# The diagonal's separate piece joined into the four pieces there by GpSimd, and its value product dropped

### Which function is being tuned?

```python
# x is (1, 2048, 128), 16 heads of dimension 8
Q, K, V = (x @ Wq), (x @ Wk), (x @ Wv)              # split into heads
r = sinusoid_rel_pos(S, dk)
term1 = einsum('bhqd,bhkd->bhqk', Q, K)
term2 = einsum('bhqd,kd->bhqk', Q, r)
term3 = einsum('hd,bhkd->bhk', u, K)[:, :, None, :]
term4 = einsum('hd,kd->hk', v, r)[None, :, None, :]
# rel_shift: pad by one column, view as (L + 1, S), take rows 1..S: a row reads its own
# query's values up to the diagonal, then a 0, then those of the next query
scores = (term1 + term3 + rel_shift(term2 + term4)) / sqrt(dk)
out = einsum('bhqk,bhkd->bqhd', softmax(scores), V) @ Wo + bo
x = layernorm(x + out)
gate, up = fp4_linear(x, w_gate), fp4_linear(x, w_up)     # 128 -> 352, blockwise FP4
x = layernorm(x + fp4_linear(silu(gate) * up, w_down))
```

### What was edited?

The separate diagonal piece becomes the first of a unit's 17 score pieces. GpSimd spreads its weights into a buffer of its own (`spread`, the same multiply as before), and once the four pieces on the diagonal have been through ScalarE it adds that buffer to the block of 128 columns that each of the four has there (`join`, in place, one instruction over four buffers). The value products are then 16 to a unit, and the four on the diagonal wait for `join`. The value products are still issued seven pieces behind, now counted in pieces that have one. `xqT` shares its buffer with `xq`.

```diff
@@ -372,7 +372,8 @@
     shift_kept = sem("shift_kept")
     piece_ready = sem("piece_ready")
     piece_taken = sem("piece_taken")
-    masked = sem("masked")
+    spread_out = sem("spread_out")
+    joined = sem("joined")
     pv_done = sem("pv_done")
     pv_free = sem("pv_free")
     own_in = sem("own_in")
@@ -515,8 +516,8 @@
 
     def values_by(n):
 
-        due = n - LAG
-        start = PIECES * GROUP * (due // (PIECES * GROUP))
+        due = T * (n // PIECES) + max(n % PIECES - 1, 0) - LAG
+        start = T * GROUP * (due // (T * GROUP))
         return max(start, due - 2) if due - start < 4 else due
 
     with ExitStack() as att:
@@ -527,6 +528,7 @@
         extra = sb("extra", [128, 2, 128], F32, att)
         ex = sb("ex", [128, 2, 128], F32, att)
         own = sb("own_sb", [128, 128], F32, att)
+        wide_ex = sb("wide_ex", [128, QB], F32, att)
         neg = sb("neg", [128, UNITS, TILES], F32, att)
         nhl = sb("nhl", [128, UNITS, 2, TILES], BF16, att)
         shT = sb("shT", [2 * TILES, 2, 128], BF16, att)
@@ -546,7 +548,7 @@
         y1 = shared[:, 1536:2048]
         x1 = sb("x1", [128, TILES * C], F32, att)
         xq = sb("xq", [128, TILES * C], F32, att)
-        xqT = sb("xqT", [128, TILES * C], F32, att)
+        xqT = xq
         y2 = sb("y2", [128, TILES * C], F32, att)
         yo = sb("yo", [128, TILES * C], F32, att)
         top = sb("top", [128, 2, 72], F32, att)
@@ -757,15 +759,15 @@
 
                 def scores(n):
 
-                    u, p = divmod(n, PIECES)
+                    u, p = n // PIECES, n % PIECES - 1
                     r, i0 = u % STACKS, QB * (u // H)
-                    if p == 0:
+                    if p < 0:
                         pe.wait_ge(shift_in[r], 32 * (u // STACKS + 1))
                     m = ring["score", n]
                     if m >= 3:
                         pe.wait_ge(piece_taken, m - 2)
                     o = piece(m)
-                    if p < T:
+                    if p >= 0:
 
                         cut = [min(max(128 * p + 32 * g - i0, 0), QB) for g in range(4)]
                         for v in (1, 0):
@@ -800,20 +802,19 @@
 
                 def values(n):
 
-                    u, p = divmod(n, PIECES)
+                    u, p = divmod(n, T)
                     g = n % ETS
-                    pe.wait_ge(piece_taken, ring["score", n] + 1)
-                    if p == T:
-                        pe.wait_ge(masked, u + 1)
+                    pe.wait_ge(piece_taken, ring["score", PIECES * u + 1 + p] + 1)
+                    if p // TILES == u // H:
+                        pe.wait_ge(joined, u + 1)
                     if p == 0:
                         pe.wait_ge(v_staged, u + 1)
                         if u % GROUP == 0 and u > 0:
                             pe.wait_ge(pv_free, u // GROUP)
                     out_cols = slice(128 * (u % GROUP), 128 * (u % GROUP) + 128)
                     for x in range(TILES):
-                        jb = p if p < T else TILES * (u // H) + x
-                        ins = pe.matmul(pv_bank[32 * x:32 * x + 32, out_cols], vst[:, u % 3, jb, :],
-                                        et[:, g, 128 * x:128 * x + 128], start=(p == 0), stop=(p == T),
+                        ins = pe.matmul(pv_bank[32 * x:32 * x + 32, out_cols], vst[:, u % 3, p, :],
+                                        et[:, g, 128 * x:128 * x + 128], start=(p == 0), stop=(p == T - 1),
                                         skip_group_check=True)
                     ins.then_inc(pv_done, 1)
 
@@ -891,10 +892,10 @@
                         if scored < due:
                             scores(scored)
                             scored += 1
-                        while valued < min(values_by(scored), scored):
+                        while valued < values_by(scored):
                             values(valued)
                             valued += 1
-                while valued < PIECES * UNITS:
+                while valued < T * UNITS:
                     values(valued)
                     valued += 1
                 for key, b in LAST:
@@ -950,15 +951,16 @@
                 def exps(n):
                     m = ring["score", n]
                     act.wait_ge(piece_ready, m + 1)
-                    if n % PIECES == T:
-                        if n // PIECES >= 2:
-                            act.wait_ge(masked, n // PIECES - 1)
-                        act.activation(ex[:, n // PIECES % 2, :], piece(m)[:, 0:128], ACT.Exp, scale=SCALE) \
-                            .then_inc(piece_taken, 1)
+                    u, p = n // PIECES, n % PIECES - 1
+                    if p < 0:
+                        if u >= 2:
+                            act.wait_ge(spread_out, u - 1)
+                        act.activation(ex[:, u % 2, :], piece(m)[:, 0:128], ACT.Exp, scale=SCALE).then_inc(piece_taken, 1)
                         return
-                    if n >= ETS:
-                        act.wait_ge(pv_done, n - ETS + 1)
-                    act.activation(et[:, n % ETS, :], piece(m), ACT.Exp, scale=SCALE).then_inc(piece_taken, 1)
+                    k = T * u + p
+                    if k >= ETS:
+                        act.wait_ge(pv_done, k - ETS + 1)
+                    act.activation(et[:, k % ETS, :], piece(m), ACT.Exp, scale=SCALE).then_inc(piece_taken, 1)
 
                 def copy_shift(u):
                     m = ring["shift", u]
@@ -975,7 +977,7 @@
                     act.copy(extra[:, u % 2, :], piece(m)[:, 0:128]).then_inc(piece_taken, 1)
 
                 def take_values(k):
-                    act.wait_ge(pv_done, PIECES * GROUP * (k + 1))
+                    act.wait_ge(pv_done, T * GROUP * (k + 1))
                     at = GROUP * (k % (H // GROUP))
                     act.copy(o_raw[:, GROUP * k // H % 2, at:at + GROUP, :].rearrange("p h c -> p (h c)"), pv_bank) \
                         .then_inc(pv_free, 1)
@@ -1049,7 +1051,7 @@
                         while scored < pieces_by(u, i):
                             exps(scored)
                             scored += 1
-                            late = scored - LAG - 1
+                            late = scored - LAG - 2
                             if late > 0 and late % (PIECES * GROUP) == 0:
                                 take_values(late // (PIECES * GROUP) - 1)
                 take_values(UNITS // GROUP - 1)
@@ -1332,7 +1334,7 @@
 
                 def stage(u):
                     if u >= 3:
-                        pool.wait_ge(pv_done, PIECES * (u - 2))
+                        pool.wait_ge(pv_done, T * (u - 2))
                     at = (u % H) * DK
                     pool.tensor_copy(vst[:, u % 3, :, 0:DK], natv[:, :, 0, at:at + DK]).then_inc(v_staged, 1)
 
@@ -1347,17 +1349,26 @@
                     pool.tensor_tensor(nshift[:, u % H, at], nhl[:, u, 0, :], nhl[:, u, 1, :], ALU.add) \
                         .then_inc(shift_kept, 1)
 
-                def mask(u):
-
-                    n = PIECES * u + T
-                    pool.wait_ge(piece_taken, ring["score", n] + 1)
-                    if n >= ETS:
-                        pool.wait_ge(pv_done, n - ETS + 1)
-                    pool.tensor_tensor(et[:, n % ETS, :].rearrange("p (n g c) -> p n g c", n=TILES, g=4),
+                def spread(u):
+
+                    pool.wait_ge(piece_taken, ring["score", PIECES * u] + 1)
+                    if u > 0:
+                        pool.wait_ge(joined, u)
+                    pool.tensor_tensor(wide_ex[:].rearrange("p (n g c) -> p n g c", n=TILES, g=4),
                                        ex[:, u % 2, :].rearrange("p (n o c) -> p n o c", n=TILES, o=1)
                                        .to_broadcast([128, TILES, 4, 32]),
                                        own[:].rearrange("p (o g c) -> p o g c", o=1, g=4)
-                                       .to_broadcast([128, TILES, 4, 32]), ALU.mult).then_inc(masked, 1)
+                                       .to_broadcast([128, TILES, 4, 32]), ALU.mult).then_inc(spread_out, 1)
+
+                def join(u):
+
+                    b = u // H
+                    slot0 = (T * u + TILES * b) % ETS
+                    pool.wait_ge(piece_taken, ring["score", PIECES * u + TILES * b + TILES] + 1)
+                    pool.wait_ge(spread_out, u + 1)
+                    one = et[:, slot0, 0:128]
+                    four = bass.AP(tensor=one.tensor, offset=one.offset, ap=[one.ap[0], [QB + 128, TILES], [1, 128]])
+                    pool.tensor_tensor(four, four, wide_ex[:].rearrange("p (n c) -> p n c", n=TILES), ALU.add)                         .then_inc(joined, 1)
 
                 pool.tensor_tensor(natq[:, :, 0, :], natq[:, :, 0, :],
                                    urow[:].rearrange("p (o c) -> p o c", o=1).to_broadcast([128, T, C]),
@@ -1378,8 +1389,10 @@
                         while scored < pieces_by(u, i):
```

(6 more changed lines are left out.)

### What did one profiled run look like?

How to read it: one execution, slowest core, us unless ns; L and a number is a source line. 1 busy time by engine, 2 the same in 40 slices (tenths; PEclk the granted TensorE clock), 3 DMA queues, 4 the chain that set the end, 5 groups by cost and what they waited for, 6 DMA issues and landing times. The chain is left out here.

```text
span 923.4 us, 52048 instructions
## 1 busy us (share of the span) xinstructions
PE 848.0 (92%) x22945; PEld 636.0 (69%) x22945; DVE 739.3 (80%) x1128; ACT 718.4 (78%) x1446; POOL 458.3 (50%) x692
## 2 busy tenths in 40 slices
PE   4667999999999999999999999999999999999833
PEld 2424888788887675677887775777877766777613
DVE  4449989898988986888988976888988967888276
ACT  3524888888888887888888888888888878888621
POOL 3461983121213755895423637994234747983111
PEclk9767999999999999999999999999999999999965
DMA  9831222122121121111221111111121111110000
GB/s 240 255 100 36 57 56 56 54 56 55 56 57 55 55 56 30 54 55 45 59 68 50 48 51 49 41 50 56 56 66 56 55 46 40 54 49 12 15 0 12
DMA packets 39138, 54.51 MB, mean 59 GB/s; under 512 B 8952, under 2 KB 30520, under 8 KB 38712
## 3 DMA queue, kind: packets, MB, share of 16 engines
q1 hardware_dynamic: 35856, 48.86, 18.5%
q10 hardware_dynamic: 3056, 2.32, 1.0%
HBM read 45.12 MB, written 5.77 MB: 55 GB/s over the span
## 5 line engine op out<-in xcount | busy, mean ns | idle before, releaser
L961 ACT ACTIVATE et<-banks 128x512 f32<-128x512 f32 x1024 | 595.8, 600 | 71.2 <-PE banks L776 20.7
L776 PE MATMUL banks<-qst,kst 98*32 98x288 bf16 (+15 forms) x5056 | 426.2, 341 | 1.0 <-ACT et L961 0.7
L1109 DVE CUSTOM_DVE_ANT_0 masked_scores<-banks,strip 128x1024 bf16<-128x1024 f32 x272 | 332.5, 1223 | 70.1 <-PE banks L725 56.9
L815 PE MATMUL banks<-et,vst 128*32 128x128 f32 x8704 | 349.2, 272 | 0.5 <-POOL et L1356 0.5
L1114 DVE TENSOR_REDUCE mx<-banks 128x1 f32<-128x1024 f32 x240 | 293.7, 1224 | 50.0 <-PE banks L719 25.4
L815 PEld LDWEIGHTS banks<-et,vst 128*32 128x32 f32 x8704 | 257.8, 110 | 45.2 <-issue 2.3
L776 PEld LDWEIGHTS banks<-qst,kst 98*32 98x32 bf16 x5056 | 163.1, 96 | 61.6 <-ACT et L961 16.5
L1356 POOL TENSOR_TENSOR et<-ex,own_sb 128x512 f32<-128x512 f32 x64 | 81.9, 1280 | 247.8 <-ACT ex L956 236.6
L719 PE MATMUL banks<-kst,qst 96*32 96x512 bf16 (+13 forms) x2560 | 190.6, 340 | 14.7 <-DVE mx L1109 7.7
L725 PE MATMUL banks<-kst,qst 96*32 96x512 bf16 (+11 forms) x2496 | 195.5, 348 | 3.3 <-DVE mx L1114 2.9
L719 PEld LDWEIGHTS banks<-kst,qst 96*32 96x32 bf16 x2560 | 76.8, 97 | 43.0 <-DVE mx L1109 15.1
(11 more groups left out here) (176 smaller groups left out, 850.6 us busy)
## 6 DMA issues: line engine op xcount, KB each, us to landing
kst<-parts_k SPq DMA_DIRECT2D x128, 96.0 KB
kst<-parts_k SPq DMA_DIRECT2D x128, 64.0 KB
qst<-parts_q SPq DMA_DIRECT2D x128, 48.0 KB
kst<-parts_k SPq DMA_DIRECT2D x128, 32.0 KB
qst<-parts_q SPq DMA_DIRECT2D x128, 32.0 KB
parts_q<-prt SPq DMA_DIRECT2D x21, 128.0 KB, 4.4
turn_sb<-turn SPq DMA_DIRECT2D x8, 256.0 KB, 7.2
qst<-parts_q SPq DMA_DIRECT2D x128, 16.0 KB
```

The costliest lines, as they stand in the source:

```text
L776: ins = pe.matmul(o[32 * g:32 * g + 32, c], kst[0:STACK_ROWS, r, v, j], qst[0:STACK_ROWS, r, v, c], start=(c.start == 0), stop=(c.stop == ...
L815: ins = pe.matmul(pv_bank[32 * x:32 * x + 32, out_cols], vst[:, u % 3, jb, :], et[:, g, 128 * x:128 * x + 128], start=(p == 0), stop=(p == T),
L961: act.activation(et[:, n % ETS, :], piece(m), ACT.Exp, scale=SCALE).then_inc(piece_taken, 1)
L1109: dve.tensor_tensor_reduce(out=masked_scores[:, e % SLOTS, :], in0=slot(e), in1=strip[:, at:at + 1024], scale=1.0, scalar=-3.0e38, op0=ALU ...
```

### What were the times without the change?

| | before |
|---|---|
| time, median of 3 | 927.3 us |
| profiled execution | 925.17 us, span 923.4 us |
| TensorE busy | 848.0 us (92%) |
| VectorE busy | 739.3 us (80%) |
| ScalarE busy | 718.4 us (78%) |
| GpSimd busy | 458.3 us (50%) |

### Did it help?

The edit cost 3.6% of the run time.

The changed kernel takes 960.6 us (median of 4 runs, 958.35 to 962.52) against 927.2 us for the kernel before: a ratio of 1.0365, 95% interval 1.0349 to 1.0382. It is 33 us slower, where 918 us was forecast. All times here are of fast runs, and one execution of a kernel, the traced one too, can lie up to 5 us off the median. The profiled execution took 959.45 us, its span is 957.6 us.

The account below looks back on a forecast made before the run. The prediction took TensorE to bound the kernel, full at the full granted clock: 927.3 - 14.1 saved on value products + 5 of waits for the add = 918 us, with 911 to 926 in 8 of 10.

Parts of the forecast that it names:

- The saving: On TensorE, one value product in 17 goes, about 0.22 us in each of 64 units, 14.1 us in all.
- The failed step: On GpSimd, 64 adds at 1.28 us, 82 us in all, make 32.55 in 50 us about 37, not full.
- the full granted clock: TensorE, from 400 to 450 us, was taken as busy for the whole 50 us at this clock.
- The direct wait: TensorE waiting for the add before the first diagonal value product: slack some 0.3 us, cost 0.08 us a unit, 5 in all.
- The strongest way to the other side: GpSimd's in-order queue reaches the add late; TensorE idles 0.35 us in each of 64 units: 22 us, 935 us; slower 0.11.

### Why was the prediction wrong?

The main cause of the 33 us is GpSimd's program order, in which one late or longer instruction holds all behind it. The change loads it in two ways. The new add costs 14.7 us by its time and place in that order alone. The rest of the change, without the add, costs an estimated 24 us, and 14.7 of these went when two instructions that had moved in the order were moved again; falls of TensorE's clock are in this part. TensorE's own wait for the add comes to 8.8 us at most. Against all this stands an estimated saving of 14 us.

**The saving was right where nothing else bounds a unit.** One value product in 17 was priced at 0.22 us, 14.1 us over 64 units, and the plain units shrank from 11.23 to 11.01 us. Not every unit gave it: with the add and its waits left out, 24 of 63 units shrank by 0.15 to 0.35 us, and a few that are as plain in GpSimd's work grew (one from 11.93 to 12.09 us). With the add left out, the copy that stages the values placed later, and the spread placed later in three units, the kernel took 919.2 us, 7 to 8 us below the kernel before. Even of these, some 3.2 us come from the spread's better place, since the three units fell from 17.5 to 16.2 us, by more than one value product.

**The failed step: the 64 adds make GpSimd's 32.55 us in 50 about 37, "so it isn't full".** It priced the adds by the mean of a stretch of over four units. That stretch held most of a unit in which GpSimd was busy 12.10 of 12.78 us and the whole of one with 11.88 of 12.79. A 1.28 us add had no room there: the first of them took 14.59 us, all of it GpSimd's own round. The 12 units with GpSimd's quantization of the hidden layer gave 12.3 us of the loss. Measured by itself, an add of the same size that nobody waits for cost 12.4 us on the kernel before (927.2 to 939.6), and 14.7 us on the changed kernel (937.1 without the add, 951.8 with it).

**The step that was missing: the change moves two things in GpSimd's order.** The prediction counted what was added and dropped, and took the spread for the old multiply. But the spread now belongs to the first piece of a unit, one place later, right ahead of the first hidden products (GpSimd's elementwise steps on the gate and up products of the feed-forward part); and the copy that stages the values waits for value products that are counted differently and come one place later. Neither costs busy time. With the add and its waits left out altogether, the kernel still took 937.1 us rather than 913. The unit with the first hidden products took 18.82 us against 17.50 before, with ScalarE idle for 3.00 us behind GpSimd and TensorE for 2.08 us behind ScalarE. Moving the copy gave back 6.7 us (930.4), 3.2 of it in the three units that open a query block. Moving the spread in three units of 64 gave another 11.2 us (919.2), 7.8 of it in these units. Together that is 17.9 us. The 3.2 us of the better place were never lost, so it accounts for 14.7 of the 24 us.

**A cost that was put at nothing: the clock.** The prediction took TensorE at the full granted clock throughout, and the kernel before has it in all these units. In the unit behind the 2.1 to 2.4 us of idle time the granted clock fell to 0.50 in 11 of 15 cases, in nine of them for some 3 us, at about 1.5 us each: 16.48 us of TensorE's time against 14.92 for the same 419 matmuls. In the traces, the changed kernel has two such falls, the one without the add three, the one with the copy moved as well one, and the one with the spread moved in three units, where this idle time is gone, none. So by the traces the clock is some 3 us of the 33, and 4.6 us of the 24.

**The direct wait was mis-sized, not missed.** It was put at 5 us, from a slack of 0.3 us in a unit. In a plain unit of the changed kernel the slack is as it was reckoned: the add ends at 478.66 us, and TensorE comes to the pair of value products with the first diagonal one at 479.10. From the kernel whose add nobody waits for (951.8 us) to the changed one (960.6 us) it is 8.8 us at most, about 3 of which can be that add's shorter duration (1.04 against 1.27 us); the list of waits has 6.9 us of TensorE's waiting for the add, in 8 waits.

**The strongest way to the other side named the right engine.** It had GpSimd late behind its elementwise steps, and 935 us. It counted only TensorE's waits for the add, 22 us, and neither the work behind the add nor the moved instructions, so it came out too low and was given too small a chance.

The Trainium skill, Perfetto Trace Analysis, section Tensor Engine Instruction, says that ScalarE, VectorE and GpSimd run their instructions strictly first in, first out. The traces agree: with the staging copy ahead of it, a hidden product began at 365.36 us, behind 5.40 us of idle time for the copy; with the copy placed later, the same product began at 359.35 us. The Trainium skill, in the section Optimization Strategy of the same page, says that a kernel can have several regimes in which the most contended engine changes. In the changed kernel it does: in the plain unit TensorE is busy for all 11.01 us and GpSimd for 3.44, in the quantization unit GpSimd for 13.86 of 14.59 us and TensorE for 12.97.

What stays open: some 6 us between 919.2 us and the estimate of 913 (927.2 less 64 x 0.22), and, with the 3.2 us of the better place, some 9 of the 24 us. Moving the staging copy in the changed kernel itself, add included, gave 958.9 us, which can't be told from 960.6. The two moves of the spread weren't tried with the add in place, so nothing here says how far the parts add up in the full kernel; nor were they tried on the kernel before. Why the clock fell in 11 of 15 like cases and not in the other four isn't shown, nor is what made the untraced executions of the kernel without the add 4 to 6 us longer than the traced one (932.1 us).

### What carries over to other kernels?

Before adding work to an engine that is half idle over the span, look at its busy share in each unit that repeats, not in a stretch of 50 us: the fullest units set the price, here 12.10 of 12.78 us on an engine that is busy for 50% of the span. Moving an instruction by one place in an in-order engine's program can cost about as much as a new one: putting the spread behind the hidden products in three units was worth 11.2 us, and an add in every unit cost 12.4. So for each instruction whose place or wait changes, list what stands behind it and who waits for that. When a change both removes and reorders work, a run that leaves the added work out shows the two apart at once. Before you put a unit's gain down to an edit, compare the granted clock of the two: here 1.5 of 17.46 us were the clock's.

### What did the runs show of the hardware?

Around the end of 2.1 to 2.4 us in which TensorE idled, the granted clock fell from 1.00 to 0.50 (1.2 GHz) in 11 of 15 cases; it came back after some 3 us in nine and some 7 us in two; behind 0.5 us of idle time at the same place it fell in none of six.

Two GpSimd adds of 128x512 in f32 differed in time: in place over the same buffer for both inputs and the output 1.04 us, and with four blocks of 128 columns from four buffers plus a second input 1.27 us. The spread multiply with two broadcast inputs took 1.27 us as well. The Trainium skill, GPSIMD Engine Reference, gives about 2.6 cycles an element for a two-input add on GpSimd (section Elementwise — side-by-side cycle accounting) and a clock of 1.2 GHz (section Specifications), from which 512 elements would be an estimated 1.11 us ahead of fixed costs. The measured 1.27 us leaves 0.16 us for these, which no run here measures apart; the 1.04 us of the add with one buffer for both inputs lies below the estimate. That the shared buffer is the reason isn't shown, since the blocks and strides differ too.
